# VectorE instead of ScalarE copies the attention accumulators of every pair of heads, seven maxima behind the pair's own

## The edit

The seven copies on ScalarE go. VectorE makes all eight: those of pairs 0 to 5 stand between its maxima, behind maximum 18 + 8p, and those of pairs 6 and 7 behind the loop, each after a reciprocal. One semaphore counts all of them.

```diff
+ACC_AT = PER_HEAD + GROUPS + LEAD
...
-            def copy_acc(pair):
-                act.wait_ge(pv_done, GROUPS * (pair + 1))
-                if pair >= 1:
-
-                    act.wait_ge(ring_ready, RING_AT["turn", pair - 1] + 1)
-                act.copy(acc_sb[:], acc_strips(pair)).then_inc(acc_copied, 1)
...
-                elif o[0] == "pv" and o[2] == GROUPS - 1:
-                    copy_acc(o[1])
...
+            def copy_acc(pair):
+                dve.wait_ge(pv_done, GROUPS * (pair + 1))
+                if pair >= 1:
+                    dve.wait_ge(ring_ready, RING_AT["turn", pair - 1] + 1)
+                dve.tensor_copy(acc_sb[:], acc_strips(pair)).then_inc(acc_copied, 1)
+
             for i in range(MAX_ITEMS):
                 take_max(i)
+                pair, at = divmod(i - ACC_AT, 2 * PER_HEAD)
+                if at == 0 and pair >= 0:
+                    copy_acc(pair)
...
-            for pair in range(PAIRS - 3, PAIRS - 1):
-                recip_pair(pair)
-            dve.wait_ge(pv_done, GROUPS * PAIRS)
-            dve.wait_ge(ring_ready, RING_AT["turn", PAIRS - 2] + 1)
-            dve.tensor_copy(acc_sb[:], acc_strips(PAIRS - 1)).then_inc(acc_last, 1)
+            recip_pair(PAIRS - 3)
+            copy_acc(PAIRS - 2)
+            recip_pair(PAIRS - 2)
+            copy_acc(PAIRS - 1)
             halo_normal(1)
...
-                if pair < PAIRS - 1:
-                    pe.wait_ge(acc_copied, pair + 1)
-                else:
-                    pe.wait_ge(acc_last, 1)
+                pe.wait_ge(acc_copied, pair + 1)
```

More of the change, by code:

```diff
@@ L323, in build @@
         kv_copied, qk_pool, hv_pool, h_halved = map(sem, ("kv_copied", "qk_pool", "hv_pool", "h_halved"))
-        xT2_ready, acc_last = sem("xT2_ready"), sem("acc_last")
+        xT2_ready = sem("xT2_ready")
         t_act, t_pool, t_dve, t_pe = map(sem, ("t_act", "t_pool", "t_dve", "t_pe"))
```

## The computation

```python
x = x + attn_a(layernorm(x))      # 2048 rows, D = 128, 16 heads of 8, RoPE
x = x + ffn(layernorm(x))
x = x + attn_b(layernorm(x))      # softmax over the heads of one row
x = x + ffn(layernorm(x))
# attn_a:
scores = einsum('bhic,bhjc->bhij', rope(q), rope(k)) / sqrt(8)
out = einsum('bhij,bhjc->bhic', softmax(scores), v)
```

## Baseline

| what | value |
|---|---|
| time, median of 3 | 169.9 us (169.87 to 169.9) |
| profiled execution | 168.08 us, span 166.2 us |
| busy share of the span | PE 90%, DVE 77%, ACT 71%, POOL 40% |
| ScalarE's copies of accumulators (line 781) | 7, median 378 ns |
| VectorE's copy, last pair (line 1053) | 1, 424 ns |
| VectorE's maxima (line 1000) | 64, median 1217 ns |
| waits of VectorE's reciprocals (line 1013) for GpSimd's sum | 8.3 us in 6, 4.6 us of it one wait |

### Profiler output for the unedited kernel

One profiled execution on the slowest core, in us unless ns is written; L12 is line 12 of the kernel. 1 busy time (PEld: TensorE's weight loads), 2 busy tenths in 40 slices (PEclk: granted clock), 3 DMA queues, 4 the chain that ended last, 5 costly groups with the idle time before them and its releaser, 6 DMA issues.

```text
span 166.2 us, 3659 instructions; the slowest of 8 cores (164.3 to 166.2 us)
## 1 busy us (share of the span) xinstructions
PE 148.9 (90%) x1330; PEld 71.1 (43%) x1330; DVE 127.6 (77%) x238; ACT 118.0 (71%) x255; POOL 67.0 (40%) x147
## 2 busy tenths in 40 slices
PE   7979987879999999999999999999796999985983
PEld 2345644423333334334333333333343555774752
DVE  6579857989979797979979979988003578989653
ACT  3278687358999898998998988989975576233161
POOL 8546967825513541473375442200110003576000
PEclk9999889999999999999999999999999699999999
DMA  5998015554334437210221120000000000000001
GB/s 127 197 313 310 26 47 137 115 60 76 55 63 68 60 56 226 24 20 8 24 28 11 12 30 0 0 6 0 0 4 0 0 4 0 0 0 0 4 0 32
DMA packets 5668, 8.90 MB, mean 54 GB/s; under 512 B 1982, under 2 KB 3152, under 8 KB 5648
## 3 DMA queue, kind: packets, MB, share of 16 engines
q1 hardware_dynamic: 3652, 7.09, 16.5%
q0 software_dynamic: 1568, 1.38, 7.3%
q10 hardware_dynamic: 432, 0.20, 0.7%
HBM read 5.59 MB, written 0.33 MB: 36 GB/s over the span
## 4 chain that ended last, share of the span: by engine, by line
PE 56%; ACT 14%; DVE 11%; POOL 8%; issue 6%; DMA 4%; SPq 0%; DVEq 0%; ACTq 0%; POOLq 0%
PE psum L1453 17%; PE psum L1436 10%; PE psum L1400 9%; ACT probs L773 6%; DMA x<-in_x 4%; PE psum L1418 2%; PE psum L1637 2%; POOL kst L388 2%; PE psum L1465 2%; PE psum L1557 2%; ACT L635 2%; PE psum L1531 2%; DVE probs L1154 1%; POOL k_parts L470 1%; POOL probs L466 1%
## 5 line engine op out<-in xcount | busy, mean ns | idle before, releaser
L1000 DVE TENSOR_REDUCE mpart<-psum 128x1 f32<-128x1024 f32 x64 | 75.8, 1218 | 6.9 <-PE psum L1400 6.5
L773 ACT ACTIVATE probs<-psum 128x512 f32<-128x512 f32 x128 | 69.6, 596 | 8.9 <-PE psum L1436 6.4
L1453 PE MATMUL psum<-probs,v 128*32 128x256 f32 x512 | 40.0, 390 | 0.0
L1436 PE MATMUL psum<-qmx,kst 50*128 50x256 bf16 x256 | 25.0, 270 | 1.4 <-ACT probs L773 0.5
L1400 PE MATMUL psum<-kst,qst 50*128 50x512 bf16 x128 | 24.6, 386 | 0.3 <-ACT kst L678 0.2
L388 POOL DMA_DIRECT2D kst<-k_parts x42 | 24.4, 590 | 0.6 <-POOL k_parts L470 0.3
L521 POOL CAST nmax_p<-nmax 128x4 bf16<-128x4 f32 x16 | 3.2, 201 | 46.5 <-DVE nmax L1007 46.5
L1400 PEld LDWEIGHTS psum<-kst,qst 50*128 50x128 bf16 x128 | 6.1, 92 | 25.2 <-issue 22.3
L1453 PEld LDWEIGHTS psum<-probs,v 128*32 128x32 f32 x512 | 10.8, 108 | 12.4 <-issue 10.7
L1436 PEld LDWEIGHTS psum<-qmx,kst 50*128 50x128 bf16 x256 | 9.7, 93 | 12.1 <-ACT probs L773 6.7
L635 ACT ACT_TABLE_LOAD x8 | 10.3, 1283 | 2.3 <-issue 2.1
(11 more groups left out here) (219 smaller groups left out, 224.1 us busy)
## 6 DMA issues: line engine op xcount, KB each, us to landing
probs<-in_trig SPq DMA_DIRECT2D x4, 512.0 KB, 10.5
x<-in_x SPq DMA_DIRECT2D x4, 256.0 KB, 6.3
w_late<-in_w_late SPq DMA_DIRECT2D x1, 832.0 KB, 5.0
kst<-k_parts POOLq DMA_DIRECT2D x14, 48.0 KB, 2.7
kst<-k_parts SPq DMA_DIRECT2D x14, 48.0 KB
kst<-k_parts POOLq DMA_DIRECT2D x14, 32.0 KB, 2.7
kst<-k_parts SPq DMA_DIRECT2D x14, 32.0 KB
qst<-q_scratch SPq DMA_DIRECT2D x2, 168.0 KB
```

Of the source, the lines that this page charges most:

```text
L773: act.activation(probs[:, (h // 2) % 2, h % 2, KT_ITEM * g:KT_ITEM * (g + 1), :].rearrange("p t n -> p (t n)"), bank(n % SLOTS), ACT.Exp, ...
L1000: dve.tensor_reduce(mpart[:, h % 2, r % QT, r // QT:r // QT + 1], max_banks(i), AX_X, ALU.max).then_inc(max_taken, 1)
L1436: last = pe.matmul(bank((first + half) % SLOTS)[:, k * OWN:(k + 1) * OWN], kst[a:b, h, t * P:(t + 1) * P], qmx[a:b, h % 2, :], start=True, ...
L1453: last = pe.matmul(acc_strips(pair)[STRIP * s:STRIP * (s + 1), :], v32[:, t, 2 * pair + e, :], probs[:, pair % 2, e, t, :], start=(it == 0 ...
```

## Measured

Run time went up by 1.6%.

In the first comparison the changed kernel took 171.55 us (median of 5, 169.52 to 171.74) and the kernel before 169.87 us (median of 5, 167.37 to 169.90). The ratio was 1.0157, 95% interval 1.0089 to 1.0225. It is taken over fast runs alone, where a run over 1.5% above the fastest of its kernel, as the two at 169.90 us are, doesn't count, so it is not the quotient of the medians, 1.0099. The same kernel compared again later, beside other runs of the kernel before, gave 170.3 us (12 runs) against 169.7 us (17 runs), ratio 1.0066 (1.0019 to 1.0113). Both intervals lie above 1, so the changed kernel is slower.

What follows compares the result with a forecast made beforehand. TensorE was taken to bound the first attention, busy 9.85 of 10 us. Terms 0.75 + 0.86 + 0.7 + 0.1 - 0.36 made 2.05 us, less about 0.5 caught up, leaving 1.5: 171.4 us predicted, range 170.2 to 172.4.

Steps and rivals of the forecast that it cites:

- delays of 0.7, 0.75 and 0.86 us: Turns of pairs 2, 3 and 4 in the first attention: later by these amounts, the copy standing behind a waiting reciprocal.
- about 0.5 us caught up by TensorE afterwards: After the delays: TensorE finds exponentials and free slots ready and ScalarE is lighter, so about 0.5 us is taken back.
- the 87.25 that pair 3 was measured from: Pair 3's turn start in the kernel before; forecast near 88.0 after the change, 0.75 us later.
- Pairs 0, 1 and 5: Pairs where the reciprocal waits little or there is none: change under 0.1 us, entered as 0.1 us in the sum.
- Pair 6: Behind the loop VectorE is idle, so the copy follows its products at once and TensorE saves 0.36 us.
- The other side: TensorE's waits for ScalarE shrink, pairs 4 to 6 each give back 0.36 us: 168.9 us; faster by over 0.2%: 0.12.
- the last one: Whole kernel: the step from the schedule's 1.5 us loss, added to 169.9 us, to the predicted 171.4 us.
- VectorE's total fits: Middle of the first attention: VectorE, busy about 9.0 of 10 us, can take about 0.42 us more a pair.

## Afterwards

### Why the prediction had the mechanism and not quite the size

The main cause of the loss is that the copies of pairs 2, 3 and 4 came late on VectorE, and TensorE, which sets the pace, stood at the three turns behind them (a turn is TensorE's transposes of a pair's copied accumulators). The turns 2, 3 and 4 came 0.63, 0.56 and 0.69 us later than before after the turn ahead of them, 1.88 us together. With just these three copies given back to ScalarE the distance from the first turn to the last fell from 73.78 to 71.86 us (before: 72.15).

**Where the lateness comes from.** The prediction said that a reciprocal one maximum ahead of each copy waits about 0.9 us for GpSimd's sum. Shown: the waits are 1.14, 0.92 and 0.99 us in the changed kernel, and with the reciprocal moved behind the copy, nothing else, all of the 1.88 us was gone (71.86 us). The same move in the kernel before changed no distance. The Trainium skill, in "PSUM — Partial Sum Buffer", section "Engine vs sequencer instructions", says that the queues of ScalarE, VectorE and GpSimdE are strict FIFO. The trace agrees: in the changed kernel the copy of pair 3 starts at 87.85, though its products had ended near 86.98, because a waiting reciprocal and a maximum stand ahead of it.

**The terms.** Forecast were delays of 0.7, 0.75 and 0.86 us, less about 0.5 us caught up by TensorE afterwards, 1.81 us. The total was 1.88 us, but both parts were too large. TensorE stood 0.72, 0.63 and 1.16 us at the three turns, where it had stood 0, 0 and 0.36 us, so 2.15 us more instead of 2.31, and its work between the turns closed up by 0.27 us instead of 0.5. The two misses partly cancel, which is luck. Part of the first is a reading: the 87.25 that pair 3 was measured from is the weight load, and the transposes start at 87.28. Pairs 0, 1 and 5 were to cost 0.1 us and cost 0.06. Pair 6 was to bring 0.36 us and brought 0.30. The forecast sum of 1.5 us stands against 1.63 us by the turns and 1.64 us by cores whose clock stayed at 0.998 or more.

**The other side.** That the lighter ScalarE might give back 0.36 us at pairs 4, 5 and 6 held for pair 6 alone (three times 0.36 us from 169.9 would be 168.8 us, not the 168.9 of the prediction). ScalarE's waits for scores rose instead, from 4.6 to 7.3 us between 46 and 130 us, since TensorE came later.

**What failed.** The step that failed is the last one: the 1.5 us of one core's schedule was added to 169.9 us, and the range up to 172.4 had no term for the clock of the slowest core, which was put at nothing without a reason, although the page before shows a slice at 0.6 of full clock late in the span. The first comparison gave a ratio of 1.0157, that is 2.7 us, outside the range by 0.2 us, though the median rose by only 1.68 us. In the five runs of the changed kernel the slowest core ended 2.7 us in the mean behind those of undisturbed clock (169.1 against 166.4), in twelve later ones 2.2 us. In the kernel before it was 2.6 us (167.3 against 164.7, 17 runs). So falls of the clock are worth more than the whole change, they hit both kernels alike, and five runs leave the comparison loose by 1 us. With more runs it gave 1.0066, and no distance had moved. That the part of 2.7 us above 1.6 us is such scatter, and not the change's, follows from that; it was not traced run by run, as the first comparison has no cores on record for the kernel before.

Second, "VectorE's total fits" was too simple. An addition of 0.42 us a pair on VectorE, with every copy left to ScalarE, drew the distances out by 0.5 us, since VectorE joined the maxima later and TensorE stood for the steps that use them (0.22 and 0.27 us at two of them). In the changed kernel this price doesn't show: no such step of the middle pairs waits, and the reciprocals wait as long as before (1.14, 0.92 and 0.99 us against 1.14, 0.93 and 0.98), so no copy is late for the load of an earlier one. With the reciprocal behind the copy the total did fit, as all of the loss went. What the load would cost in the changed kernel if the turns did not hold TensorE up was not measured by itself.

### What to carry to other kernels

Before work is moved to another engine, look at what stands just ahead of its new place in that engine's order. A wait that cost nothing (about 1 us at each of three pairs here) becomes a wait of everything behind it, and the total busy time doesn't show it. Where the slowest of eight cores is timed, read a schedule's change from distances between like events and from cores whose clock stayed at full: here the distances repeated to 0.03 us and the means of such cores to 0.02 us, while the ratio of the same kernel was 1.0157 once and 1.0066 once.

### What the runs showed of the hardware

The granted clock falls on single cores in a stage that all cores run alike. In the changed kernel's windows from 150 to 160 us, core 3 fell to half, that is from 2.4 to 1.2 GHz, and core 7 didn't. After the stretch and its length the lines give busy us (and instructions) of PE, PEld, DVE, ACT and POOL, then the granted clock and the DMA. Core 3 first, then core 7:

```profile
150.00:155.00 5.00, 2.98 (x19) 2.58 (x17) 4.89 (x9) 1.62 (x3) 2.78 (x5) 0.81 0.00 0
155.00:160.00 5.00, 5.00 (x23) 4.23 (x22) 1.24 (x7) 0.29 (x1) 0.00 (x0) 0.50 0.01 3
```

```profile
150.00:155.00 5.00, 2.97 (x22) 2.48 (x21) 4.89 (x8) 1.77 (x4) 2.87 (x6) 1.00 0.00 0
155.00:160.00 5.00, 4.57 (x30) 3.13 (x29) 3.54 (x17) 1.57 (x6) 0.00 (x0) 1.00 0.02 3
```

From 145 to 150 us both had TensorE busy for 4.54 of the 5 us at full clock, and from 150 us on the longest idle time of TensorE ahead of the fall was 1.51 us on either. The fall came in the window from 150 to 155 us: eight transposes that started at 153.77 took 2.08 us on core 3, and the same eight, from 153.94, took 1.16 us on core 7. Core 3 ended 2.7 us after core 7. That this falls on one core and not on another was seen, and why was not tried.
